# Copying u inside SBUF, with the small work on new slots and in both small banks

## What was changed

u goes from the four `xs` to `du` by twelve DMAs from SBUF to SBUF, four for each block, and the DRAM tensor `u_d` goes away. `xs[2]` gets a buffer of its own, so that the load of the next image no longer waits for it. The softplus and projection pieces of the second half of a block, and the group norm of layer 0, use bank `ma`; the others keep `mp`. The table of slots is new. `pool_weighs`, which gives every second unit to GpSimd, is as it was.

```diff
@@ -59,7 +59,7 @@
 PRE_V = (gn(1) + ["po", "r1", "rr", "cv0", "cv1"] + gn(2) + ["s1", "b1"] + ["dl00", "dl01", "dl10", "dl11"])
-PRE_A = (["ln1", "ex1", "xp", "er", "wl", "w0", "w1", "ln2", "ex2", "xs0", "xs1", "xf0", "xs2", "xf1", "xs3",
+PRE_A = (["ln1", "ex1", "xp", "er", "wl", "w0", "w1", "ln2", "ex2", "xs0", "xs1", "xs2", "xf0", "xf1", "xs3",
           "xt0", "xt1", "xd"] + [f"{s}{j}{h}" for j in range(2) for h in range(2) for s in SOFT])
@@ -75,20 +75,20 @@
 AT = {
-    "sync": {"u2": 0, "in": 3, "x3": 30, "x1": 42, "u": 59, "bc": 62, "u0": 64, "u1": 76},
-    "pe": {"dt20": 0, "dt21": 4, "cb0": 6, "cb1": 8, "ga1": 10, "ga3": 11, "gb1": 12, "gb3": 13, "r": 17,
-           "w0": 21, "l0": 24, "l1": 25, "w1": 29, "ga4": 30, "gb4": 32, "cv0": 33, "c0": 37, "c1": 39,
-           "cv1": 40, "ga2": 47, "gb2": 49, "xf0": 54, "xf1": 56, "xt0": 58, "xt1": 60, "dt00": 65,
-           "dt01": 69, "dt10": 76, "dt11": 80},
-    "act": {"z20": 1, "z21": 5, "rt1": 14, "rt3": 15, "xp": 16, "xw": 17, "er": 18, "mz0": 18, "wl": 20,
-            "mz1": 21, "w0": 24, "ge": 26, "w1": 32, "rt4": 34, "x4": 36, "c0": 38, "c1": 40, "rt2": 51,
-            "xs0": 53, "xs1": 54, "xf0": 55, "xs2": 56, "xf1": 57, "xs3": 58, "xt0": 59, "xt1": 61,
-            "xd": 62, "z00": 66, "z01": 70, "z10": 77, "z11": 81},
-    "pool": {"du2": 9, "du0": 73, "du1": 85},
-    "dve": {"dl20": 3, "cb0": 7, "dl21": 7, "st1": 8, "cb1": 9, "st3": 10, "sp1": 11, "sp3": 12, "ve1": 13,
-            "ve3": 14, "nm1": 15, "nm3": 16, "m0": 19, "wl": 19, "m1": 22, "x3": 28, "st4": 29, "sp4": 31,
-            "ve4": 33, "nm4": 35, "cv0": 39, "cv1": 46, "st2": 46, "sp2": 48, "ve2": 50, "nm2": 52,
-            "dl00": 68, "dl01": 72, "dl10": 79, "dl11": 83},
+    "sync": {"in": 0, "x3": 46, "x1": 64, "u0": 70, "bc": 73, "u1": 75, "u2": 91},
+    "pe": {"dt20": 0, "ga1": 5, "dt21": 6, "gb1": 8, "cb0": 11, "r": 15, "cb1": 15, "ga3": 19, "w0": 21,
+           "gb3": 23, "w1": 26, "cv0": 32, "l0": 39, "l1": 40, "cv1": 45, "ga4": 47, "gb4": 50,
+           "ga2": 54, "gb2": 57, "c0": 57, "c1": 60, "xf0": 65, "xf1": 66, "xt0": 69, "xt1": 70,
+           "dt00": 73, "dt01": 74, "dt10": 81, "dt11": 82},
+    "act": {"z20": 2, "z21": 8, "rt1": 11, "xp": 14, "er": 17, "wl": 20, "w0": 25, "rt3": 26, "xw": 29,
+            "mz0": 30, "w1": 31, "mz1": 34, "ge": 42, "rt4": 53, "x4": 56, "c0": 59, "rt2": 60, "c1": 62,
+            "xs0": 63, "xs1": 64, "xs2": 65, "xf0": 67, "xf1": 68, "xs3": 69, "xt0": 71, "xt1": 72,
+            "xd": 73, "z00": 75, "z01": 77, "z10": 83, "z11": 85},
+    "pool": {"du2": 12, "du0": 82, "du1": 90},
+    "dve": {"st1": 3, "dl20": 5, "sp1": 7, "dl21": 10, "ve1": 10, "nm1": 13, "cb0": 14, "cb1": 17,
+            "st3": 17, "wl": 19, "sp3": 22, "ve3": 25, "nm3": 28, "m0": 32, "m1": 36, "cv0": 38, "x3": 44,
+            "st4": 45, "sp4": 49, "cv1": 52, "ve4": 52, "st2": 53, "nm4": 55, "sp2": 56, "ve2": 59,
+            "nm2": 62, "dl00": 78, "dl01": 80, "dl10": 86, "dl11": 88},
 }
@@ -113,7 +113,6 @@
     bc_d = nc.dram_tensor("bc_d", [2, 2 * STATES, DIRS, L], F32).ap()
-    u_d = nc.dram_tensor("u_d", [NBLK, DIRS, DBLK, L], F32).ap()
     with ExitStack() as ctx:
@@ -151,6 +150,7 @@
         xin = sb("xin", [C, L])
+        xrev = sb("xrev", [C, L])
         xr = [sb(f"xr{p}", [C, L]) for p in range(2)]
@@ -162,7 +162,7 @@
         ra = sb("ra", [128, 3])
-        xs = [r1[:, 0:L], r1[:, L:2 * L], xin[:, :],
+        xs = [r1[:, 0:L], r1[:, L:2 * L], xrev[:, :],
               xwrap[:, :, :].rearrange("p h w -> p (h w)")[:, 0:L]]
...
@@ -233,6 +233,11 @@
             eng.wait_ge(sum_done, b * UNITS + u + 1)
+        def wait_u(eng, b):
+
+            for j in range(NBLK):
+                wait(eng, u_in[j], b * 64)
+
         def wait_spread(eng, sems, b, half, m):
@@ -260,8 +265,9 @@
                     sp.sem_inc(waits_passed)
-                passed(u_out, b * 64 + 64)
-                sp.dma_start(du[:, j, :], u_d[j].rearrange("k d t -> (k d) t")).then_inc(u_in[j], 16)
+                for k in range(DIRS):
+                    sp.dma_start(du[DBLK * k:DBLK * (k + 1), j, :], xs[k][DBLK * j:DBLK * (j + 1), :]
+                                 ).then_inc(u_in[j], 16)
             def spread(sems, tiles, wait_user, b, p, half, m, row):
@@ -285,26 +291,17 @@
                     passed_step(prev, b - 1, "cv1")
-                    passed(u_out, b * 64)
                     sp.dma_start(xin[:, :], x_of(b)).then_inc(x_in, 16)
-                if s == AT["sync"]["u"]:
-                    passed_step(prea, b, "xs3")
-                    for j in range(NBLK):
-                        passed(u_in[j], b * 16)
-                    for k in range(DIRS):
-                        sp.dma_start(u_d[:, k, :, :], xs[k]).then_inc(u_out, 16)
                 if s == AT["sync"]["bc"]:
...
                                      ).then_inc(bc_out, 16)
-                for j in range(2):
+                for j in range(NBLK):
                     if s == AT["sync"][f"u{j}"]:
+                        if j == 0:
+                            passed_step(prea, b, "xs3")
                         load_u(b, j)
-
-            def late(b, p, s):
-                if s == AT["sync"]["u2"]:
-                    load_u(b, 2)
             def post(b, p, s):
...
@@ -393,16 +389,17 @@
                 job(bank, steps, b, f"gb{n}", [(t[0:C, 0:1], gmean[:, :], sm[:, n - 1, 16:17])], [(vsteps, f"ve{n}")])
-            def low_rank(steps, vsteps, b, j, h):
-                job("p", steps, b, f"dt{j}{h}", [(mp[:, :], dtw[:, j, f, :], xb[:, f, HALF * h:HALF * (h + 1)])
-                                                 for f in range(2)], [(vsteps, f"dl{j}{h}")])
+            def low_rank(bank, steps, vsteps, b, j, h):
+                t = ma if bank == "a" else mp
+                job(bank, steps, b, f"dt{j}{h}", [(t[:, :], dtw[:, j, f, :], xb[:, f, HALF * h:HALF * (h + 1)])
+                                                  for f in range(2)], [(vsteps, f"dl{j}{h}")])
             def pre(b, p, s):
...
                 if s == at["ga1"]:
-                    group_mean("p", prep, prev, b, 1)
+                    group_mean("a", prep, prev, b, 1)
                 if s == at["gb1"]:
-                    group_variance("p", prep, prev, b, 1)
+                    group_variance("a", prep, prev, b, 1)
                 if s == at["r"]:
@@ -431,19 +428,19 @@
                             wait_step(pe, prea, b, f"xs{f}")
-                            job("p", prep, b, f"x{d}{h}",
-                                [(mp[:, :], xpj[:, f, :], xs[f][:, HALF * h:HALF * (h + 1)])],
+                            job("pa"[h], prep, b, f"x{d}{h}",
+                                [((mp, ma)[h][:, :], xpj[:, f, :], xs[f][:, HALF * h:HALF * (h + 1)])],
                                 [(prea, f"x{d}{h}")])
...
                             wait_step(pe, prea, b, "xt1")
-                            low_rank(prep, prev, b, j, h)
+                            low_rank("pa"[h], prep, prev, b, j, h)
             def late(b, p, s):
...
                     if s == AT["pe"][f"dt2{h}"]:
-                        low_rank(latep, latev, b, 2, h)
+                        low_rank("p", latep, latev, b, 2, h)
             def post(b, p, s):
@@ -494,7 +491,7 @@
             def body(i, p, has_post, has_pre):
-                held["p"] = [(prev, i, "dl11")]
+                held["p"], held["a"] = [(prev, i, "dl10")], [(prev, i, "dl11")]
                 for u in range(UNITS):
@@ -502,10 +499,6 @@
                     fillers(i, p, 2 * u + 1, has_post, has_pre)
-                if has_post:
-                    for s, sample, n in held["a"]:
-                        wait_step(pe, s, sample, n)
-                    held["a"] = []
             def fillers(i, p, s, has_post, has_pre):
@@ -552,19 +545,19 @@
                 return img.rearrange("p (h w) -> p h w", w=WW)
-            def softplus(steps, vsteps, psteps, b, j, h):
+            def softplus(steps, psteps, b, j, h, t):
                 wait_step(act, psteps, b, f"dt{j}{h}")
...
                     act.wait_ge(exp_done, (b - 1) * UNITS + HALF_UNITS + PASS * (j + 1))
-                nc.scalar.activation(delta[:, j, HALF * h:HALF * (h + 1)], mp[:, :], ACT.Identity,
+                nc.scalar.activation(delta[:, j, HALF * h:HALF * (h + 1)], t[:, :], ACT.Identity,
                                      bias=dtb[:, j:j + 1]).then_inc(steps.sem, 1)
-                nc.scalar.activation(mp[:, :], mp[:, :], ACT.Abs, bias=dtb[:, j:j + 1]).then_inc(steps.sem, 1)
+                nc.scalar.activation(t[:, :], t[:, :], ACT.Abs, bias=dtb[:, j:j + 1]).then_inc(steps.sem, 1)
                 wait_step(act, steps, b, f"ab{j}{h}")
-                nc.scalar.activation(mp[:, :], mp[:, :], ACT.Exp, scale=-1.0).then_inc(steps.sem, 1)
+                nc.scalar.activation(t[:, :], t[:, :], ACT.Exp, scale=-1.0).then_inc(steps.sem, 1)
                 wait_step(act, steps, b, f"ee{j}{h}")
```

(32 more changed lines are left out.)

## The program it belongs to

```python
x = x + L0(gn(x))   # per image: 8 experts of 3x3 convolution mixed by a routing, then the convolution
x = x + L1(gn(x))   # selective scan in 4 directions, below
x = x + L2(gn(x))   # max of rolled differences, 1x1 convolution, batch norm, gelu
x = x + L3(gn(x))   # Fourier and fractional Fourier mixing, a second part of the kernel

# L1: D = 96, L = 1024, K = 4 directions, N = 16 states, R = 6
xs = stack([xf, xt, xf[..., ::-1], xt[..., ::-1]])        # xt: rows and columns exchanged
dts, Bs, Cs = split(einsum('bkdl,kcd->bkcl', xs, x_proj_weight), [R, R + N])
delta = softplus(einsum('bkrl,kdr->bkdl', dts, dt_projs_weight) + dt_projs_bias)
h = exp(delta * A) * h + (delta * u) * B                  # u is xs; a scan over L, for each state
y = sum over states of h * C                              # then + xs * Ds, directions turned back, summed
```

## Baseline

| what | us |
|---|---|
| median of 3 runs | 6678.0 |
| profiled execution, its own time | 6691.27 |
| profiled execution, span of the trace | 6689.4 |
| GpSimd (POOL) busy | 5568.1 (83%) |
| TensorE (PE) busy | 5300.8 (79%) |
| VectorE (DVE) busy | 5289.2 (79%) |
| ScalarE (ACT) busy | 3475.3 (52%) |
| du read from u_d, issue to landing | 4.0 |

### Its profile

One profiled execution on the slowest core, in us unless ns is written; L12 is line 12 of the kernel. 1 busy time (PEld: TensorE's weight loads), 2 busy tenths in 40 slices (PEclk: granted clock), 3 DMA queues, 4 the chain that ended last, 5 costly groups with the idle time before them and its releaser, 6 DMA issues. The chain is left out here.

```text
span 6689.4 us, 55564 instructions
## 1 busy us (share of the span) xinstructions
PE 5300.8 (79%) x11296; PEld 2140.3 (32%) x11296; DVE 5289.2 (79%) x4735; ACT 3475.3 (52%) x4151; POOL 5568.1 (83%) x2410
## 2 busy tenths in 40 slices
PE   5888888878888887788888877888888788886648
PEld 2333333333333333333333333333333333332213
DVE  3888888888888888888888888888888888888372
ACT  3555555555555545555555555555545555554220
POOL 3998998999998989998899899989989899889200
PEclk7899999899999988999999899999988898998776
DMA  3444344434443443344344434443444344334106
GB/s 105 121 128 106 101 111 120 112 101 117 128 107 94 112 124 100 103 128 121 92 108 117 119 98 114 128 110 100 109 119 108 101 122 128 97 100 110 41 16 173
DMA packets 295161, 727.16 MB, mean 109 GB/s; under 512 B 122020, under 2 KB 122564, under 8 KB 292548
## 3 DMA queue, kind: packets, MB, share of 16 engines
q1 hardware_dynamic: 291268, 711.92, 40.7%
q10 hardware_dynamic: 3584, 12.58, 0.6%
HBM read 625.65 MB, written 98.57 MB: 108 GB/s over the span
## 5 line engine op out<-in xcount | busy, mean ns | idle before, releaser
L491 PE MATMUL ypsum<-state,ident 128*128 128x512 f32 x6144 | 3126.9, 645 | 606.9 <-POOL state L754 357.9
L746 POOL TENSOR_TENSOR state<-du,bt 128x1024 f32<-128x1024 f32 x1536 | 3583.5, 2355 | 6.4 <-PE ypsum L491 5.8
L703 ACT ACTIVATE decay<-delta,aneg 128x1024 f32<-128x1024 f32 x1536 | 1697.4, 1111 | 1562.2 <-DVE state L977 1097.4
L754 POOL TENSOR_TENSOR state<-state,ct 128x1024 f32<-128x1024 f32 x768 | 1806.4, 2352 | 387.9 <-DVE state L971 387.7
L491 PEld LDWEIGHTS ypsum<-state,ident 128*128 128x128 f32 x6144 | 1223.3, 205 | 2184.2 <-issue 1679.8
L971 DVE TENSOR_TENSOR_SCAN state<-decay,state 128x1024 f32<-128x1024 f32 x768 | 1751.1, 2280 | 158.8 <-ACT decay L703 154.0
L971 DVE TENSOR_TENSOR_SCAN decay<-decay,state 128x1024 f32<-128x1024 f32 x768 | 1753.5, 2283 | 75.3 <-ACT decay L703 46.1
L977 DVE TENSOR_TENSOR state<-decay,ct 128x1024 f32<-128x1024 f32 x768 | 936.6, 1220 | 64.7 <-DMA ct<-bc_d 9.6
L486 PE MATMUL ypsum<-yn,ident 128*128 128x512 f32 x384 | 310.1, 953 | 376.7 <-ACT yn L644 292.1
L381 PE MATMUL mp<-xpad,r 96*96 96x512 f32 x1152 | 530.2, 596 | 1.6 <-DVE xr L886 0.9
L860 DVE SCALAR_TENSOR_TENSOR delta<-delta,mp 128x512 f32<-128x512 f32 x192 | 130.6, 680 | 468.6 <-ACT mp L567 468.5
(11 more groups left out here) (169 smaller groups left out, 3375.2 us busy)
## 6 DMA issues: line engine op xcount, KB each, us to landing
bt<-bc_d SPq DMA_DIRECT2D x2048, 128.0 KB, 2.9
ct<-bc_d SPq DMA_DIRECT2D x2048, 128.0 KB, 3.4
du<-u_d SPq DMA_DIRECT2D x96, 512.0 KB, 4.0
u_d<-r SPq DMA_DIRECT2D x64, 384.0 KB
bc_d<-r SPq DMA_DIRECT2D x64, 256.0 KB, 11.9
xin<-in_x SPq DMA_DIRECT2D x32, 384.0 KB, 4.3
u_d<-xin SPq DMA_DIRECT2D x32, 384.0 KB
u_d<-xwrap SPq DMA_DIRECT2D x32, 384.0 KB
```

Source lines behind the costliest of these rows:

```text
L491: last = nc.tensor.matmul(ypsum[:, HALF * h:HALF * (h + 1)], ident[:, :], state[u % STATE_RING][:, HALF * h:HALF * (h + 1)], start=(m == 0 ...
L703: nc.scalar.activation(decay[u % DECAY_RING][:, :], delta[:, j, :], ACT.Exp, scale=aneg[:, j, n:n + 1]).then_inc(exp_done, 1)
L746: nc.gpsimd.tensor_tensor(state[u % STATE_RING][:, :], du[:, j, :], bt[m][:, :], ALU.mult).then_inc(dbu_done, 1)
L754: nc.gpsimd.tensor_tensor(h, h, ct[m][:, :], ALU.mult).then_inc(pool_weighed, 1)
```

## A guess before measuring

The prediction took GpSimd to bound the loop, busy 173.5 of 193.8 us per sample. From 6678 us it took 188 for the reload of u and 150 for scan waits, giving 6340 us, range 6220 to 6500.

## Measured

The edit saved 7.2% of the run time.

The kernel after takes 6200.25 us, the median of 4 runs (6200.06 to 6206.58), against 6682.31 us for the kernel before beside it (6676.46 to 6693.44, 4 runs): a ratio of 0.9279, 95% interval 0.9263 to 0.9295, 482 us less. The prediction was 6340 us with a range from 6220 to 6500: the direction was right, the gain was larger than the range allowed.

The account below looks back on a forecast made before the run.

Parts of the forecast that it names:

- The bottleneck and the floor: Loop over samples: GpSimd's 173.5 us of work per sample stay; only its 20.3 us of idle time can be won.
- The reload, a wait of 188 us that would go in full: GpSimd's wait for u from DRAM, about 6.1 us per sample: nearly all 188 us come through with copies inside SBUF.
- The wait for VectorE's scans, of which 150 of 383 us would go: GpSimd's waits for VectorE's scans in the 31 samples after the first, 383.2 us: 150 us of them go.
- VectorE has only 173.5 - 159.1 = 14.4 us of slack in a sample: VectorE, busy 159.1 us beside GpSimd's 173.5 per sample: so not all of GpSimd's wait for scans goes.
- VectorE's stalls at the softplus (427.7 us) and three slots in place of two between a softplus and its sum: VectorE standing for ScalarE's softplus: the third slot, with two banks in turn, takes perhaps half of its stalls away.
- The second bank, taken as a help to VectorE: Two banks in turn, with the third slot, take perhaps half of VectorE's softplus (427.7 us) and convolution (166.6 us) stalls away.
- The way to a slower kernel, a wait for scans that grows to 640 us: VectorE stalls between slots 45 and 82, GpSimd's scan wait grows from 383: about 6750 us; slower by over 0.2%: 0.08.
- ScalarE, TensorE and the spectral layer unchanged: ScalarE, TensorE and the spectral layer behind the loop keep their work; no term in the sum.

## Looking back

### Why the gain was larger than predicted

**The main cause.** GpSimd is the bottleneck, its work in the loop did not change (173.5 us per sample before, 173.4 after), and the kernel got faster by the time that GpSimd no longer stood idle. In the traces its three waits in the loop sum to 577.5 us before (for VectorE's scans 383.2, for the reload of u 188.5, for TensorE's sums 5.8) and 101.5 us after (62.7, none, 38.8): 476 us, where the measured times differ by 482. The forecast had 338 us. The fall of the wait for the scans is where it was short: 320 us went, not 150. Against that stand 33 us by which the wait for TensorE's sums grew, a term that the forecast put at nothing. The same sum of waits accounts for each kernel that was run, within 19 us:

| kernel | time, us | GpSimd's waits in the loop, us | time above after | waits above after |
|---|---|---|---|---|
| before | 6682.3 | 577.5 | 482 | 476 |
| before, with the copies inside SBUF alone | 6568.4 | 465.3 | 368 | 364 |
| after, with u through DRAM | 6680.1 | 562.8 | 480 | 461 |
| after, with all the old slots | 6633.2 | 537.8 | 433 | 436 |
| after, with the old slots for slots 0 to 40 | 6400.3 | 309.8 | 200 | 208 |
| after, with one small bank for the work ahead of the scan | 6852.3 | 745.2 | 652 | 644 |
| after, with five of six softplus sums one slot earlier | 6228.8 | 128.0 | 29 | 27 |
| after | 6200.3 | 101.5 | 0 | 0 |

**The parts do not add up; each carries the others.** The copies inside SBUF alone gain 116 us. The new slots and both banks, with u still through DRAM, gain nothing (6680.1 against 6684.7 us). The copies and both banks on the old slots gain 52 us (6633.2 against 6684.7). The copies and the new slots with one bank lose 167 us (6852.3 against 6685.1). Only the three together gain 482.

**The bottleneck and the floor: right.** GpSimd's 173.5 us of work per sample were taken as a floor, so that only its idle time, 20.3 us in the sample read, could be won. The trace after has 173.4 us of work and 3.4 us of idle time. The sample read was a little worse than most: 577.5 us of waits are 18.6 us in each of 31 samples.

**The reload, a wait of 188 us that would go in full: right for the whole change, wrong as a gain of its own.** The wait did go to zero. With the copies alone, though, the product of u and delta waited 120.6 us for delta instead: its two inputs came within a few us of each other, and taking away the later uncovered the other. In the traced sample of before, delta was complete 3.6 us after GpSimd had begun to stand, and the reload 2.2 us after that. The kernel gained 116 us and not 188. The late slots then set that product far enough behind the softplus; with them no such wait is left in the loop.

**The wait for VectorE's scans, of which 150 of 383 us would go: this is the step that failed.** It fell by 320 us, to 62.7. The term was held down by the argument that VectorE has only 173.5 - 159.1 = 14.4 us of slack in a sample. But such a slack is enough if no stretch asks for more than VectorE can give. At GpSimd's pace, a sample of 173.5 us, the scans (48 of 2.29 us) and VectorE's products by C (24 of 1.22 us) fill 48 of any 60 us, an estimate, and leave 12 us for small work. In the 60 us behind the product of u and delta for block 2, VectorE had 14.5 us of small work before and 12.0 after. GpSimd lost 9.4 us there before and nothing after. Later in the same sample of before it waited for no scan at all for 107 us (3091 to 3198 us of the trace). With only the pieces of slots 0 to 40 put back on their old slots, the wait for scans was 309.5 us, 247 more than after, and the kernel took 6400.3 us. That these slots carry the wait is shown by that run; that it is the crowding of VectorE there, and not another effect of the same slots, rests on the busy times.

**The reason given for it, VectorE's stalls at the softplus (427.7 us) and three slots in place of two between a softplus and its sum: wrong as a lever on GpSimd.** VectorE's waits for the softplus did shrink, to 2.0 us in the loop. But with five of the six sums one slot earlier the kernel takes 6228.8 us, only 29 us more. The largest of VectorE's stalls for the softplus in the traced sample of before, 4.2 and 5.3 us, lay in its late part, where GpSimd had no wait for a scan.

**The second bank, taken as a help to VectorE: a different role.** It keeps TensorE from standing. With one bank TensorE waited 281.2 us for VectorE's softplus sums and 189.8 us for ScalarE's copies, the state sums behind them came late, and GpSimd waited 430.4 us for state buffers; the kernel took 6852.3 us. In that kernel the pieces of the last softplus also stood 3 to 5 slots later. The Trainium skill, Perfetto Trace Analysis, section "Matmuls" under "Optimizing Tensor Performance", advises that independent groups of matmuls rotate through PSUM banks, so that one is emptied while the next is made. The kernel with one bank for this work agrees, at 652 us above the kernel after. On the old slots it did not help: both banks took 6633.2 us there and one bank 6568.4. Why is not shown.

**The way to a slower kernel, a wait for scans that grows to 640 us:** it did not come; it was 62.7 us.

**ScalarE, TensorE and the spectral layer unchanged: right** for their work; TensorE's busy time even fell from 5300.8 to 5056.9 us with the same 11296 matmuls, as its granted clock rose (0.90 to 0.95 in the two samples). GpSimd hardly waited for TensorE before (5.8 us), so nothing shows this to be a cause of the gain. GpSimd's wait for TensorE's sums, left out of the forecast, grew to 38.8 us.

### What to carry to other kernels

Where engines run fixed programs side by side, ask of the bottleneck's waits in which part of the cycle they lie, and compare the second engine's work in that part: an average slack says neither that a stretch fits nor that it doesn't. Before crediting a removed wait in full, look when the other input of the same instruction comes. Where a transfer is slow, compare its bytes, its rate and the share of the DMA engines before blaming the memory that it goes to. Denser placing of short jobs and the buffers that they turn over in have to be changed together: either alone gave little or made this kernel slower.

### What the runs showed of the hardware that was not expected

The write of u to DRAM, four DMAs of 384 KB, ran at the rate of about three of the 16 DMA engines. The stretch from its first issue to the start of the reload, in the kernel before (the last three numbers are TensorE's granted clock, the DMA engines' share and GB/s):

```profile
3103.60:3110.70 7.10, 6.64 (x17) 2.81 (x16) 6.89 (x5) 6.31 (x8) 7.10 (x4) 1.00 0.15 40
3110.70:3116.00 5.30, 3.55 (x9) 1.21 (x7) 5.30 (x4) 4.31 (x6) 5.30 (x3) 1.00 0.23 83
3116.00:3120.00 4.00, 0.75 (x1) 0.30 (x2) 1.66 (x2) 3.96 (x5) 4.00 (x3) 0.94 0.64 178
3120.00:3128.50 8.50, 8.50 (x18) 3.79 (x17) 4.48 (x2) 3.27 (x6) 6.02 (x3) 0.83 0.18 75
```

The four rows add up to 2.07 MB, which is u (1.57 MB) and the write of B and C issued behind it (0.52 MB). In the last row 75 GB/s went at a share of 0.18, the time of 2.9 engines of 16. At 75 to 83 GB/s the 1.57 MB of u take 19 to 21 us, an estimate; 24.9 us passed from the first issue to the reload, and 24.8 us (2937.5 to 2962.3) in the kernel after with u through DRAM. So the 18 us behind the last issue are mostly the time of moving u with few engines at work. DRAM as such was not slow: 256 KB to it landed in 3.1 us where no write of u stood ahead (11.9 us behind one), beside 2.7 to 3.3 us for the copies of 128 KB inside SBUF. The destination of each write has the 3 blocks as its outermost dimension; that this sets the number of engines was not tested. Nor was a write of u over more engines, so the copies inside SBUF are shown to beat this round trip, and not every way through DRAM.
